# Gated cross-attention and MoE block: moving the last context split behind the transposes of the second layer norm

## The edit

ScalarE's copy of the last context is moved behind the high parts of the transposed normed rows 0 and 1. VectorE's subtraction for it is moved behind the shared gate's products and the low parts of these rows. On TensorE the projection of tile 3 over pairs 4 to 6 is moved from behind the transposes of the normed rows 0 and 1 to before them.

```diff
@@ ScalarE
             act.preload_act_table(ACT.Sqrt)
-            copy_ctx(HP - 1, 1)
...
                 if g == 0:
                     for tt in tiles:
                         split_nT_hi(tt, t_bank[tt], "xT2", "xhi2")
+                    copy_ctx(HP - 1, 1)
                     first_weights_hi(3)
@@ VectorE
             normed_rows(x1, 0, ln2_groups[0], 2)
-            ctx_split_lo(HP - 1, 1)
             for tt in ln2_groups[0]:
                 shared_logit(tt)
             for tt in ln2_groups[0]:
                 split_nT_lo(tt, t_bank[tt], "xhi2", "xlo2")
+            ctx_split_lo(HP - 1, 1)
             residual(ln2_groups[1])
@@ TensorE
             attend(HP - 1, 1)
-            project(3, range(HP // 2))
+            project(3, range(HP - 1))
             for tt in range(NS):
                 transpose_normed(tt, t_bank[tt], "norm2", "xT2")
-            project(3, range(HP // 2, HP - 1))
             project(2, (HP - 1,))
             project(3, (HP - 1,))
```

## The program it belongs to

```python
def _L0_xattn_ref(hidden_q, kv_c, Wq, w_kc_q, w_kc_kv, W_qr, W_kr, Wo):   # b=2, s=256, l=512, H=16
    q_big = jnp.einsum('bshk,hkq->bshq', (hidden_q @ Wq.T).reshape(b, s, H, K), w_kc_q)
    kv_rope = kv_c * cos[None] + _rotate_half(kv_c) * sin[None]
    q_r = jnp.einsum('bshq,hqr->bhsr', q_big, W_qr)
    k_r = jnp.einsum('bld,hdr->bhlr', kv_rope, W_kr)
    attn = jax.nn.softmax(jnp.einsum('bhsr,bhlr->bhsl', q_r, k_r), axis=-1)
    ctx_c = jnp.einsum('bhsl,bld->bhsd', attn, kv_rope)
    ctx_lat = jnp.einsum('bhsd,hkd->bshk', ctx_c, w_kc_kv)
    return ctx_lat.reshape(b, s, H * K) @ Wo.T

def _L0_ffn_ref(h, ...):          # 512 tokens, 64 experts of width 64, top 8, and a shared expert
    logits = x @ gate_w.T
    topv, topi = jax.lax.top_k(logits, TOP_K)
    W = jnp.zeros((N, E), x.dtype).at[jnp.arange(N)[:, None], topi].set(softmax(topv))
    gate, up = split(jnp.einsum('nh,eih->nei', x, gu_w))
    out = jnp.einsum('nei,ehi->nh', jax.nn.silu(gate) * up * W[:, :, None], dp_w)
    return out + sigmoid(x @ sh_gate1_w.T) * shared_expert(x)

x = x + jnp.tanh(g_xattn[0]) * _L0_xattn_ref(_layernorm(x), ctx_512, ...)
x = x + jnp.tanh(g_ffn[0]) * _L0_ffn_ref(_layernorm(x), ...)
```

## The kernel as it stood

| what | value |
|---|---|
| time, median of 3 runs | 299.64 us |
| the profiled execution: its time, its span | 301.44 us, 299.7 us |
| granted TensorE clock, mean over the span | 0.994 |
| PE busy | 286.8 us, 96% of the span, 1864 matmuls |
| DVE busy | 227.6 us, 76% |
| ACT busy | 151.9 us, 51% |
| POOL busy | 67.6 us, 23% |
| the chain that ended last | PE 82%, DVE 7%, ACT 4%, DMA 2% |
| its lines | L1025 30%, L1076 14%, L915 9%, L902 8%, L934 4% |

### Profiler output for the unedited kernel

The page is one execution under the profiler, slowest core; times in us unless marked ns, Lnnn a source line. Parts: engine busy times, 40 slices in busy tenths (PEclk is TensorE's granted clock), DMA queues, the critical chain, the costliest instruction groups (busy, mean ns, idle before and its releaser), DMA issues.

```text
span 299.7 us, 5303 instructions
## 1 busy us (share of the span) xinstructions
PE 286.8 (96%) x1864; PEld 235.2 (78%) x1864; DVE 227.6 (76%) x414; ACT 151.9 (51%) x305; POOL 67.6 (23%) x48
## 2 busy tenths in 40 slices
PE   7589999999999999899999899999999999999995
PEld 3456677777777777588888788888888888888895
DVE  2577787878787878655588988877877788877876
ACT  2447687878787878885437232333223332233310
POOL 0610000000000000222020334443444334443420
PEclk9889999999999999999999999999999999999999
DMA  7940121303131150031010545544555445545102
GB/s 241 302 100 3 38 92 25 104 15 112 26 103 21 39 198 2 0 107 53 2 52 5 152 148 172 167 130 153 164 174 145 148 155 166 174 128 163 45 1 70
DMA packets 14434, 30.69 MB, mean 102 GB/s; under 512 B 2192, under 2 KB 2960, under 8 KB 14416
## 3 DMA queue, kind: packets, MB, share of 16 engines
q1 hardware_dynamic: 14416, 30.45, 32.7%
HBM read 29.79 MB, written 0.66 MB: 102 GB/s over the span
## 4 chain that ended last, share of the span: by engine, by line
PE 82%; DVE 7%; ACT 4%; DMA 2%; issue 1%; POOL 1%; SPq 1%; DVEq 0%; POOLq 0%
PE twin L1025 30%; PE twin L1076 14%; PE twin L915 9%; PE twin L902 8%; PE twin L887 5%; PE twin L888 4%; PE twin L857 4%; PE twin L934 4%; DMA ctx_sb<-in_ctx 2%; ACT prob L372 2%; DVE nmax L601 2%; PE twin L825 1%; PE twin L808 1%; ACT probT L332 1%; DVE Q L549 1%
## 5 line engine op out<-in xcount | busy, mean ns | idle before, releaser
L297 POOL TENSOR_TENSOR ffn_lo<-ffn_raw,ffn_hi 128x768 fp32r<-128x768 f32 x33 | 60.9, 1846 | 181.9 <-ACT ffn_hi L332 181.9
L476 ACT ACTIVATE probT<-twin 128x512 f32<-128x512 f32 x32 | 19.1, 597 | 80.5 <-PE twin L1025 80.5
L1025 PE MATMUL twin<-nT_hi,ffn_hi 128*128 128x512 f32 (+1 forms) x144 | 54.5, 378 | 0.0
L1025 PE MATMUL twin<-nT_lo,ffn_hi 128*128 128x512 f32 (+1 forms) x144 | 54.2, 377 | 0.0
L1025 PE MATMUL twin<-nT_hi,ffn_lo 128*128 128x512 f32 (+1 forms) x144 | 54.2, 376 | 0.0
L1076 PE MATMUL twin<-ffn_hi,Q 128*128 128x256 f32 x264 | 51.7, 280 | 0.8 <-DVE Q L746 0.8
L739 DVE TENSOR_TENSOR prob<-probT 128x512 f32<-128x512 f32 x29 | 45.5, 1571 | 2.2
L601 DVE TENSOR_REDUCE nmax<-twin 128x2 f32<-128x1024 f32 x32 | 39.1, 1221 | 9.4 <-PE twin L888 8.7
L332 ACT ACTIVATE probT<-twin 128x1024 f32<-128x1024 f32 x32 | 33.0, 1030 | 26.2 <-PE twin L902 26.0
L372 ACT ACTIVATE prob<-twin,nmax 128x512 f32<-128x512 f32 x64 | 43.3, 688 | 5.3 <-DVE nmax L601 5.3
L1076 PEld LDWEIGHTS twin<-ffn_hi,Q 128*128 128x128 f32 x264 | 42.5, 188 | 2.7 <-DVE Q L746 1.0
(11 more groups left out here) (116 smaller groups left out, 385.6 us busy)
## 6 DMA issues: line engine op xcount, KB each, us to landing
ffn_raw<-in_w_experts SPq DMA_DIRECT2D x33, 384.0 KB, 3.4
probT<-routed SPq DMA_DIRECT2D x60, 128.0 KB, 2.9
raw_a<-in_w_fold_a SPq DMA_DIRECT2D x8, 320.0 KB, 4.2
raw_b<-in_w_fold_b SPq DMA_DIRECT2D x8, 320.0 KB, 3.3
ffn_raw<-in_w_fold_r SPq DMA_DIRECT2D x8, 288.0 KB, 4.0
x_sb<-in_x SPq DMA_DIRECT2D x2, 256.0 KB, 4.4
result<-normed SPq DMA_DIRECT2D x4, 128.0 KB, 1.8
con<-in_consts SPq DMA_DIRECT2D x1, 352.0 KB, 6.3
```

Source lines behind the costliest of these rows:

```text
L297: nc.gpsimd.tensor_tensor(ffn_lo[slot][:, :], ffn_raw[slot][:, :], ffn_hi[slot][:, :].bitcast(F32), ALU.subtract).then_inc(s["w_lo"], 1)
L1025: last = mm(dst[:, cols], w, y[:, c, cols], start=(n == 0), stop=(n == 3 * NC - 1))
```

## On the chip

New time over old: 1.0058, so slower.

| | before | after |
|---|---|---|
| median of 13 runs | 300.45 us (298.76 to 301.58) | 302.24 us (300.42 to 303.25) |
| ratio after / before | | 1.0058, 95% interval 1.0033 to 1.0085 |
| span of the profiled execution | 299.7 us | 300.8 us |

A forecast was written before the change was run, and what follows sets the result against it. TensorE was taken to set the pace, with the chain running through the release of x1. Releasing x1 1.5 us later shifts all behind it: 299.64 + 1.5 = 301.1 us, range 300.0 to 302.4.

The forecast's parts named there:

- The time ends later only if TensorE stops or the start of x1 moves, and all behind x1 shifts by as much: From 147.1 to 150.9 us TensorE is fed without gaps; only its stopping or a moved x1 release (150.73) ends later.
- The change removes no work; it moves the split behind the transposes and puts nine products ahead of them: At the last context split: work unchanged; 21 products of 0.118 us put the transposes at 149.6 instead of 148.55.
- The pause is 1.5 us: TensorE, done with its transposes near 150.1, idles some 1.5 us until ctxT_lo ends near 151.65.
- The three products of tile 2 take 0.6 us with the restart: After TensorE's pause, these products take about 0.6 us, releasing x1 near 152.25 instead of 150.73.
- 301.1 us: Forecast time of the whole changed kernel: 299.64 + 1.5, half a per cent slower, inside the 1% band.
- The standard deviation starts earlier and gains nothing: On ScalarE, up to 0.6 us sooner without the context copy ahead; no gain, as transposes did not wait for normed rows.
- The copy on ScalarE is over before VectorE is ready for it: ScalarE's context copy ends about 151.1; VectorE's nT_lo pair ends near 151.22, with ctxT_lo 0.41 later.
- A second wait at the transposes of tiles 2 and 3 could make it 303 us: Pause also disturbs that handover and the expert ring's start: another 1.5 us wait, 303 us; over 1% slower given 0.10.

## Looking back

### Why the prediction was right, and where its terms were off

The main cause is a pause of 1.47 us on TensorE, in which it waits for the low part of the last context; with it the residual rows (x1) of tile 2 start 1.66 us later, and everything behind shifts with them. The kernel took 1.0058 of the time before (1.0033 to 1.0085), which is 1.7 us of 300. Times below that name no clock are counted from the first product behind the last `attend`.

- **The time ends later only if TensorE stops or the start of x1 moves, and all behind x1 shifts by as much.** Right. From the start of x1 of tile 2 to the end of the span it is 148.97 us before and 148.95 after, and between 148.89 and 148.94 in four further kernels in which parts of the change were put back or the products divided otherwise. It is the delay of x1 that is paid: with only the split put back, TensorE also stood 0.43 us behind the start of x1, for the low parts of the normed rows, but its next wait, for the normed rows of tile 2, was 0.40 instead of 0.56 us, and from x1 to the end it was 148.89 us as elsewhere.
- **The change removes no work; it moves the split behind the transposes and puts nine products ahead of them.** Right: the counts are unchanged, and so are the engines' busy totals but for 0.9 us on TensorE and 0.2 on VectorE. The pause of 1.47 us needs both halves. With only TensorE's order put back, the pause was 0.40 us and x1 came 0.61 us later than before (ratio 1.0011, 0.9986 to 1.0036). With only the split put back there was no pause for it; x1 came 0.51 us later (1.003, 1.0002 to 1.0058) because VectorE was still in the low parts of the normed rows. Together it is 1.66, more than 0.61 + 0.51. The chain is one: transposes, high parts, two low parts, the context's low part, product. The late transposes move its start by 1.05 us, and what stands behind the transposes on TensorE to cover it shrinks from nine products to none. With 15 products behind the transposes and the split still late, the loss was gone (0.9997, 0.9973 to 1.0022).
- **The pause is 1.5 us.** Right: 1.47. The start of the chain was exact: the weight load of the transposes was put 2.47 us behind the first product and came there. The end of the context's low part was put at 4.52 and came at 4.48: the instructions of VectorE overlap their neighbours, so that two nT_lo and one ctxT_lo take 1.08 us (149.99 to 151.07) where the lengths 0.76 and 0.41 add up to 1.17. Two larger errors cancel, which is luck. The transposes were taken to end at 2.97 and ended at 3.17, which shortens the pause by 0.20 us; the handover from the end of VectorE's low part (151.07) to the start of TensorE's product (151.22), 0.15 us, was left out, which lengthens it.
- **The three products of tile 2 take 0.6 us with the restart.** This term was too small. From the end of the context's low part (151.07) to x1 (151.85) it is 0.78 us: the handover of 0.15 us that had been left out, and 0.63 from the first product's start. These 0.18 us more, less the 0.04 by which the low part was early, are the difference between the forecast 1.52 us and the measured 1.66.
- **301.1 us.** The kernel measured 302.24 us, near the top of the stated range of 300.0 to 302.4. Of the 1.1 us between them 0.8 lies in the base: the kernel before had a median of 299.64 us in the first three runs and of 300.45 in the 13 of the comparison. The other 0.3 is a difference of the medians of 1.8 us in place of 1.5.
- **The standard deviation starts earlier and gains nothing.** Right. It starts 0.24 us before the first product instead of 0.40 behind it, and the normed rows end at 1.03 us instead of 1.65. TensorE took them at 2.57. Before, it had hardly waited for them: its four transposes took 0.63 us and take 0.60 now that the rows are ready long before. With six products ahead of the transposes the earlier rows are used (transposes at 0.82), and x1 still starts at 3.70 against 3.60 before, because as many products stand ahead of it.
- **The copy on ScalarE is over before VectorE is ready for it.** Right in order: it was put at 0.1 us ahead of the end of VectorE's two low parts and ended 0.24 us ahead of it (150.51 and 150.75). With the copy alone put back, the pause was still 1.47 us and the ratio 1.0064 (1.0034 to 1.0093), though the high part was there about four microseconds before VectorE took it up. VectorE's order is what binds: the subtraction stands behind the two low parts. The Trainium skill ("Trainium Architecture — The Big Picture", section "Inside one NeuronCore") says that each engine has its own instruction stream and that the engines synchronize only through semaphores; the trace agrees, as ScalarE's earlier place moved nothing in VectorE's.
- **A second wait at the transposes of tiles 2 and 3 could make it 303 us.** It did not come. TensorE's wait for those normed rows is 0.56 us both before and after.

One thing the prediction did not use: `project` waits for the context's low part ahead of its first product, and that product reads only the high part, which was ready at 150.51, 0.56 us before the low part. A wait placed ahead of the second product would let one product run in the pause; what that is worth no run shows.

### What to carry to other kernels

Where each engine runs a fixed list, the pause for a late operand is the end of its producer chain, with the handover (0.15 us here), minus the end of the independent work queued in front of its consumer; so count both ends from a common point in the trace before moving either. The loss was 0.2 us more than the pause: x1 came 1.66 us later with a pause of 1.47, and 0.61 later with one of 0.40. Two moves that look separate, one lengthening the chain and one shortening the cover, can cost more together (1.66 us) than apart (0.61 and 0.51). Before moving an operation to clear the way for another, look whether the consumer of the other was waiting at all: here TensorE had hardly waited for the normed rows (its four transposes took 0.63 us before and 0.60 after), and the 0.62 us gained on them bought nothing.

### What the runs showed of the hardware

The stretch up to the last `attend`, for which TensorE's list is the same in all six kernels, took between 144.70 us (both halves of the split put back) and 147.66 us (TensorE's order put back) in the profiled executions. That is 3 us, more than the effect under study, and it comes from the first 22 us: from the products of L825 that start between 18.78 and 21.69 us to the end of the last `attend` it is 125.9 to 126.0 us in all six. The busy times by stretch, first of the kernel with the split put back, then of the one with TensorE's order put back (the number behind the five engines is the granted clock):

```profile
8.00:12.00 4.00, 2.52 (x21) 1.65 (x20) 3.59 (x14) 3.07 (x7) 2.75 (x5) 1.00 1.07 276
12.00:16.00 4.00, 3.25 (x23) 2.41 (x24) 1.92 (x4) 1.78 (x3) 3.25 (x6) 1.00 1.07 355
16.00:20.00 4.00, 3.38 (x19) 2.40 (x18) 3.82 (x6) 2.04 (x6) 0.00 (x0) 1.00 0.21 61
```

```profile
8.00:12.00 4.00, 2.92 (x18) 2.42 (x17) 3.30 (x10) 3.33 (x7) 1.84 (x4) 0.59 1.05 270
12.00:16.00 4.00, 2.83 (x9) 2.44 (x10) 0.77 (x2) 0.60 (x1) 3.92 (x7) 0.50 1.06 342
16.00:20.00 4.00, 4.00 (x21) 2.85 (x20) 2.06 (x4) 1.78 (x3) 0.13 (x1) 0.63 0.33 90
```

One ran these 12 us at the full 2.4 GHz, the other mostly at half of it, 1.2 GHz. The first four transposes of the keys take 0.66 us in the first and 1.12 in the second. Up to the transposes of the normed rows near 9 us TensorE ran the same products in both; it paused 0.25 us on the way there in the first, and 0.39 and 0.78 us in the second. Pauses of this size alone do not explain the lower clock, since with only ScalarE's copy put back TensorE paused 0.54 and 0.59 us in that time, and 2.45 us behind it, at a granted clock of 1.00 throughout. What made the clock fall in one and not in the other, these runs do not settle. One kernel shows both cases too: over the 35 runs of the kernel before, the mean granted clock lay between 0.983 (302.27 us, the slowest) and 1.000 (298.47 us, the fastest). The Trainium skill tells of these two levels, and of the same kernel showing another number of slow matmuls at its start from run to run ("TensorE: Matmul & The Clock Gate", section "What's actually happening"); the trace agrees, with granted clocks of 1.00 and 0.50 and slow stretches in some executions only.

At 149 to 152 us, with TensorE idle for 1.47 of 3 us, the granted clock of the kernel after stayed at 1.00, and so it did in the 4 us behind: the pause cost no clock.

```profile
149.00:152.00 3.00, 1.53 (x13) 1.33 (x12) 1.24 (x4) 1.66 (x4) 0.69 (x1) 1.00 0.00 0
152.00:156.00 4.00, 3.44 (x30) 3.24 (x29) 3.36 (x12) 1.25 (x4) 1.17 (x1) 1.00 0.36 98
```
